# Pieces stored once, the shared expert in the routing's tail, and normalising on ScalarE in the last stage

### Which function is being tuned?

```
x = x + layernorm(attention(layernorm(x)))          # x: 4 x 1024 x 128, f32
x = x + layernorm(moe(layernorm(x)))

attention: xn = layernorm(x) * g + b; q, k, v of 16 heads with 8 dims each
           softmax(q k^T / sqrt(8) + relative sinusoidal bias) v, then w_out
moe:       64 experts, 8 chosen of each token in 4 of 8 groups, 128 slots per expert
           out    = sum over the chosen of weight * w2(silu(w1 x) * (w3 x))
           shared = shared_down(silu(shared_gate x) * (shared_up x))
           moe    = out + shared
```

### Which lines change?

In the projection, q's three pieces are stored once each (3 x 128 KB a chunk, 6 x 128 KB before) and k's in four places (6 before); the loads of the stacks read pieces more than once, in 12 DMAs and one for the values per group (8 and one before). The chunks are unrolled, `x` is loaded straight into the residual's buffer, ScalarE normalises in place of VectorE, and ScalarE no longer writes q's first piece (VectorE casts it). The stacks live from the projection on: VectorE fills their gap rows and GpSimd the rows of ones ahead of the first chunk (GpSimd did all of that at the start of the attention), and the bias rows, q, k and values of group 0, first batch, are loaded in the projection. The shared expert's matmuls run in the routing's tail, and its result is stored as the first sum table, which so isn't zeroed. Rows of the sum tables hold the tokens in another order, so that the last stage reads 2 KB at a time and partition. The last stage issues all loads at once, adds three tables on VectorE alone, normalises on ScalarE, and is unrolled.

The diff, cut to its core:

```diff
-MAIN = [(0, 0), (0, 1), (1, 0), (1, 1)]
-REST = [(0, 2), (2, 0)]
+TILES_T = T // P
+K_RUN = HD * T // P
+MAIN = [(0, 0), (1, 1), (0, 1), (1, 0)]
+REST = [(2, 0), (0, 2)]
...
+GAP_AT = SHIFT_AT[1]
+Q_PLACE = (1, 2, 0)
+K_PLACES = 4
...
+SHARED_PE, SHARED_ACT, SHARED_DVE = ((1, 0), (2, 0), (3, 4)), ((1, 8), (2, 0), (3, 4)), ((1, 12), (2, 16), (2, 22), (3, 12))
...
+def load_side(engine, stacks, q_image, k_image, b, g, side):
+    chunks = slice(2 * b, 2 * b + 2)
+    mine = slice(SIDE_HEADS * side, SIDE_HEADS * (side + 1))
+    heads = slice(HG * g + SIDE_HEADS * side, HG * g + SIDE_HEADS * (side + 1))
+    for stack, image, placed in ((stacks.q[g], q_image, Q_PLACED), (stacks.k[g], k_image, K_PLACED)):
+        for r, places in placed(side):
+            engine.dma_start(stack[r:r + 2 * HD, :, mine, :].rearrange("r c h i -> r c (h i)"),
+                             image[chunks, places, :, heads, :].rearrange("c u d h i -> (u d) c (h i)")).then_inc(stacks.loaded[g], 16)
...
-            def store(pair, a):
-                chunk = bass.ds(pair * 2 + a, 1)
-                wait_apart(sp, counts, (const_in, CONSTS), (q_split[a], pair * 3 + 6))
-                for u in range(2):
-                    sp.dma_start(q_image[0][chunk, u].rearrange("o w d h i -> (o d h) w i"), q_main(q_piece[a], u)).then_inc(stored[a], 16)
-                sp.dma_start(q_image[1][chunk].rearrange("o u d h i -> (o d h) u i"), q_rest_of(q_piece[a])).then_inc(stored[a], 16)
-                wait_apart(sp, counts, (const_in, CONSTS), (k_split[a], pair * 3 + 6))
-                for u in range(2):
-                    sp.dma_start(k_image[0][chunk, u].rearrange("o w d h i -> (o d h) w i"), k_main(k_piece[a], u)).then_inc(stored[a], 16)
-                sp.dma_start(k_image[1][chunk].rearrange("o u d h i -> (o d h) u i"), k_rest_of(k_piece[a])).then_inc(stored[a], 16)
-                wait_apart(sp, counts, (const_in, CONSTS), (v_done[a], pair + 2))
-                sp.dma_start(v_columns[:, bass.ds(pair * (2 * PER) + a * PER, PER), :],
-                             vst[a][:].rearrange("p j h c -> p j (h c)")).then_inc(stored[a], 16)
...
+            for c in range(CHUNKS):
+                a = c % 2
+                sp.wait_ge(q_split, 4 * (c + 1))
+                sp.dma_start(q_image[c].rearrange("w d h i -> (d h) w i"), q_piece[a][:]).then_inc(q_stored[a], 16)
+                sp.wait_ge(k_first_done, c + 1)
+                sp.wait_ge(k_split, 3 * (c + 1))
+                for first, pieces in ((0, slice(0, 2)), (2, slice(0, 3, 2))):
+                    sp.dma_start(k_image[c, first:first + 2].rearrange("w d h i -> (d h) w i"), k_piece[a][:, pieces, :]).then_inc(k_stored[a], 16)
+                sp.wait_ge(v_done, c + 1)
+                sp.dma_start(v_columns[:, c * PER:(c + 1) * PER, :], vst[a][:].rearrange("p j h c -> p j (h c)")).then_inc(v_stored[a], 16)
+                if c == 0:
+                    sp.wait_ge(bias_split, 3)
+                    for half in range(2):
+                        columns = slice(half * CHUNK, (half + 1) * CHUNK)
+                        sp.dma_start(bias_q_image[half].rearrange("w e h i -> (e h) w i"), bias_p[:, :, columns]).then_inc(bias_stored, 16)
+                if c == 1:
+                    sp.wait_ge(bias_stored, 16 * 6)
+                if c in (1, 2):
+                    load_bias_side(sp, stacks, bias_q_image, bias_k_image, 0, c - 1)
+                if c == 3:
+                    for v in range(2):
+                        sp.wait_ge(q_stored[v], 16)
+                        sp.wait_ge(k_stored[v], 32)
+                        sp.wait_ge(v_stored[v], 16)
+                if c in (3, 4):
+                    load_side(sp, stacks, q_image, k_image, 0, 0, c - 3)
+                if c == 5:
+                    load_values(sp, stacks, v_columns, 0, 0)
...
-            def norm_rows(pair, a):
-                dve.wait_ge(rstd_done[a], pair + 1)
-                dve.wait_ge(turned[a], pair + 1)
-                for j in range(PER):
-                    ins = nc.vector.tensor_scalar(xn[a][:, j, :], xc[a][:, j, :], mv[a][:, j, 0:1], rstd[a][:, j:j + 1],
-                                                  ALU.subtract, ALU.mult)
-                ins.then_inc(xn_done[a], 1)
...
+            for g in range(GROUPS):
+                for stack, value in ((stacks.k[g], 1.0), (stacks.q[g], 0.0)):
+                    V.memset(stack[GAP_AT:GAP_AT + P // 4, :, SIDE_HEADS:HG, :], value).then_inc(stacks.gaps_done, 1)
+            norm_stats(0)
...
+            def normalise(c):
+                a = c % 2
+                act.wait_ge(less_done, c + 1)
+                if c >= 2:
+                    act.wait_ge(turned, c - 1)
+                for j in range(PER):
+                    ins = A.activation(xn[a][:, j, :], x1[:, c * PER + j, :], ACT.Identity, scale=rstd[a][:, j:j + 1], bias=less[a][:, j:j + 1])
+                ins.then_inc(xn_done, 1)
...
-            sp.dma_start(ident[:], ident_in).then_inc(ident_ready, 16)
-            for g in range(GROUPS):
+            for g in range(1, GROUPS):
...
-                    sp.dma_start(k["x1"][:, n * PER:(n + 1) * PER, :],
-                                 x[n * CHUNK:(n + 1) * CHUNK, :].rearrange("(t p) d -> p t d", p=P)).then_inc(x_in[n], 16)
...
-                    for s in sums:
+                    for s in sums[1:]:
...
+            for c in range(CHUNKS):
+                sp.wait_ge(s_kept, c + 1)
+                sp.dma_start(sums[0][0:N, :].rearrange("(p t) d -> p t d", p=P)[:, c * PER:(c + 1) * PER, :],
+                             k["shared"][:, c * PER:(c + 1) * PER, :]).then_inc(cleared, 16)
...
+            def shared_h(c):
+                dve.wait_ge(s_sig_done, c + 1)
+                if c >= 2:
+                    dve.wait_ge(s_down, c - 1)
+                V.tensor_tensor(s_h[c % 2], s_pair[c % 2][:, 0:CHUNK], s_sig[c % 2], ALU.mult).then_inc(s_half, 1)
+                dve.wait_ge(s_half, c + 1)
+                V.tensor_tensor(s_h[c % 2], s_pair[c % 2][:, CHUNK:2 * CHUNK], s_h[c % 2], ALU.mult).then_inc(s_h_done, 1)
...
-            high = slice(SIDE_HEADS, HG)
-            first, last = REST_AT[1] + 2 * REST_ROWS, MAIN_AT[1]
-            for g in range(GROUPS):
-                for stack in (q_stack[g], k_stack[g]):
-                    G.memset(stack[first:last, :, high, :], 0.0).then_inc(gaps_done, 1)
-            pool.wait_ge(gaps_done, 2 * GROUPS)
-            for g in range(GROUPS):
-                for side in range(SIDES):
-                    r = SHIFT_AT[side]
-                    G.memset(k_stack[g][r:r + SHIFT_ROWS, :, SIDE_HEADS * side:SIDE_HEADS * (side + 1), :], 1.0).then_inc(ones_done, 1)
-            pool.wait_ge(ones_done, SIDES * GROUPS)
...
-                    ins = G.tensor_scalar(base_id[:, t:t + 1], k["lane"][:], float(t * P), None, ALU.add)
+                    ins = G.tensor_scalar(base_id[:, t:t + 1], k["lane"][:], float(TILES), float(t), ALU.mult, ALU.add)
...
+            def shared_gate(c):
+                act.wait_ge(s_up, c + 1)
+                if c >= 2:
+                    act.wait_ge(s_half, c - 1)
+                else:
+                    act.wait_ge(pv_done, ALL_UNITS * TILES_T)
+                A.activation(s_sig[c % 2], s_pair[c % 2][:, 0:CHUNK], ACT.Sigmoid).then_inc(s_sig_done, 1)
+            def shared_keep(c):
+                act.wait_ge(s_down, c + 1)
+                A.copy(k["shared"][:, c * PER:(c + 1) * PER, :].rearrange("p t d -> p (t d)"), s_pair[c % 2][:, 0:CHUNK]).then_inc(s_kept, 1)
...
+            def shared_up(c):
+                if c == 0:
+                    pe.wait_ge(max_done, ALL_UNITS * SLOTS)
+                elif c >= 2:
+                    pe.wait_ge(s_kept, c - 1)
+                mine = k["xfT"][:, c * CHUNK:(c + 1) * CHUNK]
+                M(s_pair[c % 2][:, 0:CHUNK], k["s_gate"][:], mine, start=True, stop=True)
+                M(s_pair[c % 2][:, CHUNK:2 * CHUNK], k["s_up"][:], mine, start=True, stop=True).then_inc(s_up, 1)
+            def shared_down(c):
+                pe.wait_ge(s_h_done, c + 1)
+                for t in range(PER):
+                    mm = M(s_pair[c % 2][:, t * P:(t + 1) * P], s_h[c % 2][:, t * P:(t + 1) * P], k["s_down"][:], start=True, stop=True)
+                mm.then_inc(s_down, 1)
...
-                if a == 0:
-                    c = r // 2
-                    dve.wait_ge(s_sig_done, c + 1)
-                    if c >= 1:
-                        dve.wait_ge(s_down, c)
-                    V.tensor_tensor(s_h[:], psS[0][:], s_sig[:], ALU.mult).then_inc(s_half, 1)
-                    dve.wait_ge(s_half, c + 1)
-                    V.tensor_tensor(s_h[:], psS[1][:], s_h[:], ALU.mult).then_inc(s_h_done, 1)
...
+                    sp.dma_start(s[v][:, tiles(c), :], sums[v][0:N, :].rearrange("(p t) d -> p t d", p=P)[:, tiles(c), :]).then_inc(loaded[c], 16)
...
+            def sum_and_stats(c):
```

(146 more changed lines are left out.)

543 lines of the change are left out of this document (220 added, 323 removed).

### What did one profiled run look like?

The page is one execution under the profiler, slowest core; times in us unless marked ns, Lnnn a source line. Parts: engine busy times, 40 slices in busy tenths (PEclk is TensorE's granted clock), DMA queues, the critical chain, the costliest instruction groups (busy, mean ns, idle before and its releaser), DMA issues. The chain is left out here.

```text
span 1205.7 us, 16669 instructions
## 1 busy us (share of the span) xinstructions
PE 878.1 (73%) x5163; PEld 281.9 (23%) x5245; DVE 792.7 (66%) x1265; ACT 696.0 (58%) x1397; POOL 599.4 (50%) x724
## 2 busy tenths in 40 slices
PE   5715999989999999998999999999883002665300
PEld 2400222222222222222222222222221001443200
DVE  6929888879788888887978888888721200222148
ACT  3500777787787778778778777877883000333200
POOL 3775100113455454544635645454476873788843
PEclk9765999999999999999999999999996555888755
DMA  5998112133311122310001120000000002777472
GB/s 161 326 254 145 43 36 71 39 85 78 106 54 35 35 62 61 87 34 3 3 3 33 35 64 2 3 2 2 3 2 2 1 2 67 154 148 141 49 205 78
DMA packets 130457, 81.84 MB, mean 68 GB/s; under 512 B 38247, under 2 KB 120003, under 8 KB 130374
## 3 DMA queue, kind: packets, MB, share of 16 engines
q1 hardware_dynamic: 101062, 68.42, 20.6%
q0 software_dynamic: 21504, 6.79, 4.7%
q10 hardware_dynamic: 7808, 5.62, 2.2%
HBM read 42.22 MB, written 61.01 MB: 86 GB/s over the span
## 5 line engine op out<-in xcount | busy, mean ns | idle before, releaser
L654 DVE TENSOR_REDUCE half_max<-s_pair 128x2 f32<-128x1024 f32 x512 | 603.3, 1219 | 136.5 <-PE s_pair L1132 135.2
L1082 ACT ACTIVATE probs<-st_bank 128x512 f32<-128x512 f32 x1024 | 555.1, 602 | 175.7 <-PE st_bank L1145 155.6
L956 POOL DMA_INDIRECT table<-rows,keys_i x256 | 255.3, 997 | 258.4 <-PE pv_bank L1154 129.4
L1145 PE MATMUL st_bank<-q_stack,k_stack 98*128 98x512 bf16 (+1 forms) x942 | 320.2, 387 | 28.2 <-ACT probs L1082 24.4
L1154 PE MATMUL pv_bank<-probs,values 128*9 128x512 f32 x2048 | 267.7, 595 | 1.9
L1132 PE MATMUL s_pair<-k_stack,q_stack 64*128 64x512 bf16 x1024 | 205.6, 399 | 30.1 <-DVE half_max L654 19.4
L1145 PEld LDWEIGHTS st_bank<-q_stack,k_stack 98*128 98x128 bf16 (+1 forms) x1024 | 81.7, 97 | 244.6 <-ACT probs L1082 152.3
L1321 POOL DMA_INDIRECT sums<-out,ids x64 | 98.7, 1542 | 41.2 <-ACT out L1384 20.8
L1132 PEld LDWEIGHTS s_pair<-k_stack,q_stack 64*128 64x128 bf16 x1024 | 49.2, 93 | 284.0 <-issue 160.5
L1335 DVE CAST ids<-xe 128x4 uint32<-128x4 f32 x16 | 3.2, 199 | 92.4 <-DMA xe<-table 55.1
L1405 PE MATMUL psX<-const_ident,xe 128*128 128x128 f32 x64 | 14.5, 367 | 61.8 <-DMA xe<-table 61.8
(11 more groups left out here) (178 smaller groups left out, 827.0 us busy)
## 6 DMA issues: line engine op xcount, KB each, us to landing
table<-blank SPq DMA_DIRECT2D x8, 772.0 KB, 5.7
xe<-table SPq DMA_DIRECT2D x16, 386.0 KB, 4.8
sums<-zeros SPq DMA_DIRECT2D x24, 256.0 KB
s<-sums SPq DMA_DIRECT2D x24, 256.0 KB, 4.1
q_main<-q_piece SPq DMA_DIRECT2D x16, 256.0 KB, 3.0
k_main<-k_piece SPq DMA_DIRECT2D x16, 256.0 KB, 2.5
q_stack<-q_main SPq DMA_DIRECT2D x32, 128.0 KB, 2.8
k_stack<-k_main SPq DMA_DIRECT2D x32, 128.0 KB, 3.0
```

The lines of the kernel that those rows point to most:

```text
L654: V.tensor_reduce(half_max[n % 2][:, h:HG:SIDE_HEADS, tile, half], s_pair[slot % S_SLOTS][:].rearrange("p (s k) -> p s k", s=SIDES), AX.X, ...
L956: pool.indirect_dma_start(out=table, out_offset=bass.IndirectOffsetOnAxis(ap=keys_i[c % 2][:, pick:pick + 1], axis=0), in_=rows[c % 2][:, ...
L1082: A.activation(probs[:, s % P_SLOTS, :], st_bank[at % ST_BANKS][:], ACT.Exp).then_inc(bank_free, 1)
L1145: M(bank(at)[:], k_stack[g][own, tile // PER, h, tile % PER * P:(tile % PER + 1) * P], q_stack[g][own, half, h, :], start=True, stop=True) ...
```

### What were the times without the change?

| what | before |
|---|---|
| median of 3 runs | 1210.88 us (1208.78 to 1212.05) |
| profiled execution: its time / its span | 1207.74 us / 1205.7 us |
| PE busy | 878.1 us, 73% |
| DVE busy | 792.7 us, 66% |
| ACT busy | 696.0 us, 58% |
| POOL busy | 599.4 us, 50% |
| DMA | 81.84 MB in 130457 packets |
| DVE busy in 1150 to 1170, 1170 to 1190, 1190 to 1206 us | 9.27, 17.45, 11.70 us |
| DMA share in 1150 to 1155, 1155 to 1160, 1160 to 1165 us | 0.25, 0.97, 1.01 |

### Faster or slower?

Change in run time: -1.7%.

The changed kernel takes 1190.19 us (median of 4 runs, 1187.89 to 1190.57), the one before 1211.3 us (median of 4, 1208.78 to 1212.05): ratio 0.9825, 95% interval 0.9806 to 0.9845. It is 21 us faster; the forecast was 1176 us with a range from 1163 to 1189 us.

The account below looks back on a forecast made before the run. The prediction took PE to bound the steady attention, some 785 us and untouched, so the change acts at the two ends. 1211 - 23 (front) + 1.5 (tail) - 1 (experts) - 13 (last stage) gives about 1176 us, range 1163 to 1189.

Parts of the forecast that it names:

- the last stage: After the experts: normalising leaves DVE, additions get faster without GpSimd, loads come at least as fast; about 13 us saved.
- the front: Projection and stack loads before the attention: attention starts near 64 us, not near 87, so about 23 us saved.
- The steady attention: Middle of the kernel, some 785 us: bound by PE, its computation not touched by the change.
- The tail: Routing, bound by POOL's scatters: shared expert can delay the last chunk's chain by about 1.5 us; its store is hidden.
- The experts: Expert stage, bound by POOL's scatter-adds: taking the shared expert away frees waiting engines, worth about 1 us.
- The way to the other side: Stack loads of groups 1 to 3 hold back the attention, tail 15 us later: about 1216 us; chance of slower 0.03.

### Why was the prediction wrong?

The change made the kernel 21 us faster where 35 were forecast. The main cause of the gain is the last stage: from the last scatter-add to the end it took 60.3 us before and 44.6 us after, 15.7 of the 17.3 us between the two profiled spans. The step that failed is the front.

- **The front, that is the projection and the loads up to the attention's start, forecast at 23 us** (the attention would start near 64 us and not near 87). It started at 75.5 us and not at 88.1, and of these 12.6 us only 7.1 were left at the second of the attention's 32 units. Two parts of the step were wrong.
  - First, a start near 64 us needs a projection that is over by then. It was read as filling about the first 60 us, and the full DMA engines from 60 to 90 us as loading stacks. But it ended at 74.3 us before the change, with its stores on the DMA engines until then, and at 74.2 us after it. Only the loads behind it went away: the first row maximum came 13.8 us after its end before, and 1.3 us after its end now. The stores did stop filling the DMA engines (share 0.98 before, 0.76 after, from 30 to 60 us), but VectorE had been as full (29.19 of 30 us) and stayed nearly so (27.94): 18.0 us of normalising and 3.1 us of the key table's split left it, and 10.7 us of gap fills, 4.3 us of mean shifts, 4.2 us of casts and 4.1 us by which a subtraction of q's split grew beside GpSimd's came to it. Most of its steps from chunk to chunk are 5.95 us and were 6.3; the second chunk is 5.2 us later, the eighth 3.1 us. That this work is the cause is read from the two traces, not shown by a run that takes it away. A kernel with the fills moved behind the first two chunks' statistics, still ahead of the first q split, started the attention at 78.7 us, later still.
  - Second, the forecast took an earlier start to stay a lead. But the first unit needs its shift (the negated row maxima), which ScalarE copies and a small transfer puts into the stack. ScalarE's stream held 54 bias loads ahead of that copy, which came 7 us late, and the shift rows were not in before 111.6 us. A kernel with the shift rows and the routing's constants issued ahead of the last head group's loads, and that group's bias loads taken off ScalarE, had its first exponential at 106.8 us and not at 112.3, was 6.1 us ahead at the last unit, and took 1182.78 us in place of 1190.19.
- **The steady attention, held to be untouched.** The changed kernel lost 2 us more of its lead there, in one pause of about 3 us near 315 us. The kernel before with only the last stage changed has such a pause too, at the same place in the work, and loses 3.5 us there; so the changed loads are not needed for it. What causes it stays open.
- **The tail, the routing of the last chunk behind the attention, forecast at 1.5 us lost through that chunk's chain.** The size was near, the mechanism not. The chain lost nothing: the last chunk's keys kept their lead of 5.0 us. The last 32 scatters did, under which the store of the shared expert's result was held to be hidden: the time from the last unit's shift to the last scatter grew from 129.9 to 132.7 us, through three pauses. In a kernel without the shared expert the pauses were gone, and it took 129.5 us. Which part of the shared expert makes them is not shown.
- **The experts, forecast at 1 us gained.** From first to last scatter-add they took 120.2 us before and 121.2 after. GpSimd bounds them with 64 scatter-adds of 1.54 to 1.55 us, and work taken off the waiting engines brought nothing that can be seen: between the eight kernels of this study the stage varied from 118.4 to 123.3 us, more than the effect. With the shared expert's matmuls gone, TensorE's mean granted clock there fell from 0.84 to 0.60 (1020 to 1140 us); whether that costs anything no run tells apart.
- **The last stage, forecast at 13 us.** Right in its mechanism, 2.7 us too small. VectorE's work paced it before and paces it after (38.4 and 25.2 us busy, 5.8 and 3.22 us for one chunk); its addition at 1153 ns fell to 678 ns once GpSimd no longer added tables beside it, and normalising on ScalarE is worth 5.4 us: with it back on VectorE the stage took 50.0 us and the kernel 1195.37. With only this stage put into the kernel before, and one more addition in it, the stage took 48.8 us and the kernel 1202.48 us against 1210.24. The forecast that larger pieces load at least as fast was true and worth nothing: with 512 B pieces, at 292 GB/s and not 382, the stage took 44.9 us against 44.6, and the kernel 1188.84 us.
- **The way to the other side**, about 1216 us, named stack loads that hold the attention back as long as before and a tail 15 us longer. The tail lost 2.7 us. The attention was held back in part, by 5.5 of 12.6 us, but it was the order in which the copy and the transfers were issued, not the loads' rate, for the same transfers in a new order won them back.

### What carries over to other kernels?

Before a stage is said to end earlier, list for its busiest engine what leaves and what comes, and what it loses beside GpSimd's instructions; here 21 us left VectorE and 23 came. Read where a stage ends from the first instruction of the next one, not from a stretch in which the engines go quiet: here 60 us were read and 74.3 were true. An earlier start of a pipeline is worth only what its next small dependent transfer keeps: put the short transfer, and the copy that feeds it, ahead of the bulk loads on every queue and every engine's stream, and see that nothing else that an in-order engine waits for slips behind them. Widening DMA pieces pays only where the loads end last in their stage.

### What did the runs show of the hardware that was not expected?

Issuing costs the issuing engine: ScalarE needed about 0.5 us for each of 54 loads and was not free before 101.6 us, although its arithmetic units had nothing to do. A VectorE instruction over 512 f32 elements took 0.69 us alone and 1.52 us when it began inside a GpSimd subtraction. A VectorE fill of 32 partitions with 2048 bf16 elements took 1765 ns as bf16 (value 1.0) and 912 ns where the same bytes were written as 1024 uint32 (value 0.0). With the gap between its scatters otherwise 0.30 us, GpSimd paused for up to 2.5 us at a time, the first pause beginning 5 to 13 us after ScalarE's last copy of the shared expert, in all five kernels that had the shared expert in the tail, and in none of the three without. In the changed kernel that last copy came at 984.25 us, with ScalarE idle for 11.44 us before it and PE done at about 969.5 us; no view shows what released it.
